# Two more taps multiplied by w2 before the sampling, in a deformable convolution on eight cores

**Profile.** One profiled execution on the slowest core, in us unless ns is written; L12 is line 12 of the kernel. 1 busy time (PEld: TensorE's weight loads), 2 busy tenths in 40 slices (PEclk: granted clock), 3 DMA queues, 4 the chain that ended last, 5 costly groups with the idle time before them and its releaser, 6 DMA issues.

```text
span 1244.9 us, 14707 instructions; the slowest of 8 cores (1222.8 to 1244.9 us)
## 1 busy us (share of the span) xinstructions
PE 1123.3 (90%) x5012; PEld 920.3 (74%) x5012; DVE 779.1 (63%) x1641; ACT 539.4 (43%) x1050; POOL 424.3 (34%) x421
## 2 busy tenths in 40 slices
PE   6899998767657978999998999999999999999993
PEld 4788877655546866887887887888888878888883
DVE  4433647444456865877867867887878764207665
ACT  5554533222324434545534544545554442216444
POOL 1501042321413544564554554563663620000000
PEclk9999999779878998999999999999999999999997
DMA  8999669999996856877967867887887844232203
GB/s 264 298 300 290 204 204 297 297 331 309 289 301 202 273 204 211 276 237 241 292 211 223 285 226 217 285 251 230 289 253 232 281 147 144 85 137 117 102 1 136
DMA packets 124723, 285.52 MB, mean 229 GB/s; under 512 B 13128, under 2 KB 54856, under 8 KB 123368
## 3 DMA queue, kind: packets, MB, share of 16 engines
q0 software_dynamic: 46496, 163.05, 40.8%
q1 hardware_dynamic: 70648, 107.89, 29.2%
q10 hardware_dynamic: 7504, 13.63, 2.9%
HBM read 213.78 MB, written 70.75 MB: 229 GB/s over the span
## 4 chain that ended last, share of the span: by engine, by line
PE 42%; DVE 12%; DMA 6%; issue 6%; another core or an unknown queue 2%; POOL 1%; ACT 1%; POOLq 0%; SPq 0%; DVEq 0%; ACTq 0%
PE bank L1662 8%; PE bank L1666 8%; PE bank L1667 8%; PE bank L280 6%; PE bank L278 6%; PE bank L279 6%; DMA g<-v,tbl 5%; DVE a L1073 3%; DVE a L1040 1%; DVE a L1043 1%; DVE ss L1073 1%; DVE z L1488 1%; DVE sl L1201 1%; DMA xf<-in_x 1%
## 5 line engine op out<-in xcount | busy, mean ns | idle before, releaser
L1662 PE MATMUL bank<-x1h,wlh 128*128 128x512 f32 x768 | 304.6, 397 | 6.5 <-DVE x1l L1216 6.5
L1667 PE MATMUL bank<-x1h,wll 128*128 128x512 f32 x768 | 301.3, 392 | 0.0
L1666 PE MATMUL bank<-x1l,wlh 128*128 128x512 f32 x768 | 301.1, 392 | 0.0
L718 ACT ACTIVATE g<-g,tbl 128x256 f32<-128x256 f32 x488 | 207.0, 498 | 185.0 <-DMA g<-v,tbl 124.7
L1073 DVE SCALAR_TENSOR_TENSOR a<-g,tbl,a 128x256 f32<-128x256 f32 x370 | 161.8, 480 | 68.6 <-DMA g<-v,tbl 67.9
L700 POOL DMA_INDIRECT g<-v,tbl x128 | 136.3, 1065 | 131.0 <-issue 38.3
L700 POOL DMA_INDIRECT g<-o_pixels,tbl x104 | 122.4, 1176 | 166.0 <-DVE ss L1073 44.1
L1662 PEld LDWEIGHTS bank<-x1h,wlh 128*128 128x128 f32 x768 | 145.9, 190 | 36.6 <-DVE x1l L1216 7.3
L704 POOL DMA_INDIRECT g<-v,tbl x112 | 119.7, 1069 | 153.2 <-DVE a L1043 71.0
L1667 PEld LDWEIGHTS bank<-x1h,wll 128*128 128x128 f32 x768 | 145.4, 189 | 30.9
L1666 PEld LDWEIGHTS bank<-x1l,wlh 128*128 128x128 f32 x768 | 145.5, 189 | 29.2
(11 more groups left out here) (185 smaller groups left out, 1920.9 us busy)
## 6 DMA issues: line engine op xcount, KB each, us to landing
v<-vb SPq DMA_DIRECT2D x112, 256.0 KB
xf<-in_x SPq DMA_DIRECT2D x64, 256.0 KB
xin<-in_x SPq DMA_DIRECT2D x31, 512.0 KB, 9.0
v<-vba SPq DMA_DIRECT2D x48, 256.0 KB, 5.0
o_pixels<-ob POOLq DMA_DIRECT2D x32, 256.0 KB, 7.1
t<-ts ACTq DMA_DIRECT2D x32, 256.0 KB
tb<-t SPq DMA_DIRECT2D x8, 1024.0 KB, 4.9
stage<-in_wl SPq DMA_DIRECT2D x12, 512.0 KB
```

What stands on the lines that cost most here:

```text
L718: ins = nc.scalar.activation(G[s][:, c, :], G[s][:, c, :], ACT.Copy, scale=TBL[p % 3][:, 1, t, w:w + 1])
L1662: ins = nc.tensor.matmul(out, wh, xh, start=k == 0, stop=False)
L1666: nc.tensor.matmul(out, wh, xl, start=False, stop=False)
L1667: return nc.tensor.matmul(out, wl, xh, start=False, stop=k == KIN - 1)
```

**Timings so far.**

| what | before |
| --- | --- |
| time, median of 3 runs | 1271.84 us (1255.48 to 1299.7) |
| the profiled execution: its own time | 1246.75 us |
| its span, slowest core (all cores) | 1244.9 us (1222.8 to 1244.9 us) |
| TensorE matmul busy | 1123.3 us, 90% |
| VectorE busy | 779.1 us, 63% |
| ScalarE busy | 539.4 us, 43% |
| GpSimd busy | 424.3 us, 34% |
| moved by DMA | 285.52 MB, mean 229 GB/s |

**Computes.**

```python
out = jax.nn.relu(bn(conv1x1(x, w1), g1, b1, m1, v1))        # 1024 -> 256 channels, 64x64 pixels
offset = conv3x3(out, w_off, b_off)                          # 18 offsets for each pixel
# deform_conv3x3: for each of 9 taps and each pixel, a position py, px from the offsets;
# the four pixels around it are gathered and weighted
sampled = gather(y0i, x0i) * ((1 - wy1) * (1 - wx1))[:, None] + gather(y0i, x0i + 1) * ((1 - wy1) * wx1)[:, None] \
        + gather(y0i + 1, x0i) * (wy1 * (1 - wx1))[:, None] + gather(y0i + 1, x0i + 1) * (wy1 * wx1)[:, None]
out = jnp.einsum('bckhw,ock->bohw', sampled, w.reshape(w.shape[0], C, K))
out = jax.nn.relu(bn(out, g2, b2, m2, v2))
x = jax.nn.relu(bn(conv1x1(out, w3), g3, b3, m3, v3) + x)    # 256 -> 1024 channels
# layer 1
t, p, g = (jnp.einsum('oc,bchw->bohw', W, x) for W in (Wt, Wp, Wg))   # 1024 -> 512 channels
...
```

**Modification.** Taps 6 and 7 become v taps, in a fourth group of v; the v stage has 64 steps instead of 48. Three of the four groups are stored twice instead of two of three, so that taps 4 and 5 now take one gather and taps 6 and 7 two. Chunks 1 to 7 keep one s tap (tap 8) of three; chunk 0 has the same five s taps as before. In the v stage 20 units (a tap of 256 pixels) are sampled instead of 22, at other steps; the scaled output o2 of chunk 0 is made at step 58 instead of behind the last step. The gathers of chunk 1 are no longer held back by the pace, and loads and splits of the weights of layer 1 lie at other steps.

```diff
-VT = 6
+VT = 8
 ST = TAPS - VT
 NVG = VT // 2
+V_FIRST = 4
...
-WIDE = 2
+WIDE = 3
...
 def s_taps(n):
-    return [*range(VT, TAPS)] + ([VT - 2, VT - 1] if n == 0 else [])
+    return [6, 7, 8, 4, 5] if n == 0 else [*range(VT, TAPS)]
...
-ORDER = ((0, 0), (0, 1), (0, 6), (1, 6), (0, 4), (0, 2), (0, 7), (1, 7), (0, 5), (0, 3), (0, 8), (1, 8), (1, 0), (1, 4), (1, 1), (1, 2), (1, 5), (1, 3))
+ORDER = ((0, 0), (0, 1), (0, 8), (1, 8), (0, 6), (0, 2), (0, 3), (0, 7), (0, 4), (0, 5), (1, 0), (1, 6), (1, 1), (1, 2), (1, 7), (1, 3), (1, 4), (1, 5))
...
-UNIT_LIST += [(p, 2 * j + i) for j in range(NVG - 1) for p in range(2) for i in range(2)]
+UNIT_LIST += [(p, 2 * j + i) for j in range(V_FIRST // 2) for p in range(2) for i in range(2)]
...
-F_STEPS = (16, 17, 19, 20, 22, 23, 25, 26, 28, 29, 30, 31, 32, 33, 36, 37, 38, 39, 41, 42, 44, 45)
+F_STEPS = (16, 18, 20, 22, 24, 26, 28, 30, 32, 34, 36, 38, 40, 42, 44, 46, 48, 50, 53, 56)
...
-T_S = ((18, 20), (21, 23), (24, 26), (27, 29), (30, 32))
-
-T_V = 43
-
-
-ENDS = [(5, 6, 8, 10, 11, 13, 14, 16, 18, 19, 20, 22)] * 2
+T_S = ((19, 21), (23, 25), (27, 29), (31, 33), (35, 37))
+
+T_V = 55
+
+O2_STEP = 58
+
+
+ENDS = [(4, 6, 8, 10, 11, 13, 14, 16, 18, 19, 20, 22), (5, 6, 8, 10, 11, 13, 14, 16, 18, 19, 20, 22)]
...
 def pace(u, i):
...
-    if u < ALONE:
+    if n < 2:
         return 0
...
-SPLIT_STEP = {1: 12, 2: 13, 3: 15, 4: 18, 5: 21, 6: 24, 7: 37, 8: 39, 9: 41}
+SPLIT_STEP = {1: 12, 2: 13, 3: 15, 4: 19, 5: 25, 6: 30, 7: 41, 8: 45, 9: 50}
 T_SPLITS = {g: w for w, g in SPLIT_STEP.items()}
-T_LOADS = {14: 4, 16: 5, 19: 6, 22: 7, 25: 8, 33: 9, 40: 10, 42: 11, 44: 12}
+T_LOADS = {14: 4, 16: 5, 21: 6, 27: 7, 33: 8, 43: 9, 52: 10}
...
-XF_STEP = 35
-P_SPLITS = {q: WL_STAGE + 4 + q for q in range(8)}
+XF_STEP = 56
+P_SPLITS = {0: (11,), 1: (12, 13), 2: (14,), 3: (15, 16), 4: (17,), 5: (18,)}
...
+            stage(11)
+            stage(12)
             for k in range(XF_SLOTS, KIN):
                 load_xf(0, k)
...
-                if g == STEPS - 1:
+                if g == O2_STEP:
                     o2(0)
                 v_evict(g)
...
-                    part = ix[:, 0:TILES, VT - 1]
+                    part = ix[:, 0:TILES, V_FIRST + 1:VT:2]
...
-            o2_low(0)
+                if g == O2_STEP:
+                    o2_low(0)
```

More of the change, by code:

```diff
@@ L687, in _ @@
                     load_tbl(2 * n + 1)
-                if n and at == 2 * VT and 2 * n + 2 < PAIRS:
+                if n and at == 12 and 2 * n + 2 < PAIRS:
                     load_tbl(2 * n + 2)
@@ L935, in _ @@
                         g_evict(KCP * c + q // 3)
-                    if c == 0 and q in P_SPLITS:
-                        split_high(P_SPLITS[q])
+                    for w in P_SPLITS.get(q, ()) if c == 0 else ():
+                        split_high(w)
                     p_gather(c, q, False)
@@ L1357, in _ @@
                         taylor(KCP * c + q // 3)
-                    if c == 0 and q in P_SPLITS:
-                        split_low(P_SPLITS[q])
+                    for w in P_SPLITS.get(q, ()) if c == 0 else ():
+                        split_low(w)
                     p_gather(c, q, False)
```

**After the run.** The kernel now needs 4.9% more time.

The changed kernel takes 1306.89 us (median of 4 runs, 1301.05 to 1316.18); the kernel before, measured again beside it, 1263.66 us. The ratio is 1.0493, with a 95% interval of 1.041 to 1.0575: slower, where no change was forecast. The ratios here, and the times given of an experiment, are of executions in which the cores of neither die were held up, so they can differ from what two medians would give.

What follows compares the result with a forecast made beforehand. The DMA engines were taken to bound the v stage, TensorE the chunk loop. The terms 47 - 38 - 4 - 7, about -2 us, gave 1268 us, range 1238 to 1294 us.

Steps and rivals of the forecast that it cites:

- a chunk loses 7.2 us, and six full chunks 43 us; with DMA and VectorE now closer to their limits I count 38: Chunk loop: two s taps less save TensorE 7.2 us a chunk, 43 us over six, counted as 38 us.
- a busy share of 90.5 in 95 us: Chunk loop: TensorE is the limit, busy 90.5 of 95 us, with DMA at 0.77.
- strongest rival: Chunk loop: 23 MB a chunk, 7 us less to hide them, half of 43 us back; about 1290 us; chance 0.18.
- The net 13.7 MB at about 307 GB/s cost 45 us: v stage: 16.8 MB of new stores less about 3 MB cost 45 us, taken as 47 us.
- about 3 MB leave the stage: v stage: two sampled units of 1 MB each and two weight blocks leave, about 3 MB.
- some 7 us from the gap behind the v stage: Gap behind the v stage: making o2 earlier takes some 7 us from it.
- isn't bound by TensorE: Chunk 0 of the loop: TensorE busy 34.5 of 48 us at its end; two more units, unpaced gathers, 4 us less.

**Why the prediction was wrong.**

The prediction said 1268 us, no change that counts: 47 us more in the v stage (the stage ahead of the loop, which multiplies w2 with every pixel and stores the products v) against 49 us won back, 38 of them in the chunk loop. The measured time was 1306.89 us, a ratio of 1.0493.

**The main cause.** The time that TensorE saved in the loop didn't exist as time of the kernel. Sampling a chunk (gathers issued by GpSimd and moved by DMA, weights on ScalarE and VectorE, sums on VectorE) takes about 89 us in the mean, and TensorE's 88.8 us a chunk lay right on top of it. With the products of two s taps (taps whose samples TensorE turns and multiplies with w2 chunk by chunk) left out of the kernel before, and nothing else changed, a chunk lost 5.4 us of TensorE's work and became 0.7 us shorter (89.7 to 89.0 us), with TensorE's wait for VectorE's folded sums up from 0.5 to 3.4 us. So the longer v stage stayed unpaid.

**The step that failed: "a chunk loses 7.2 us, and six full chunks 43 us; with DMA and VectorE now closer to their limits I count 38".** The first half is right: a chunk has 365 matmuls instead of 406, and TensorE is busy for about 83 us of it instead of 88.2. The second half took a busy share of 90.5 in 95 us to mean that TensorE alone sets the time, and allowed 5 us for DMA and VectorE. The six chunks together became 9.6 us longer, not 38 shorter. The very stretch that the 90.5 us were read from, on core 1, holds the sign of the second limit, a wait of TensorE for VectorE's sums (us in total, times, longest):

```profile
PE bank L1607 <- DVE sum L1110: 3.9, 1, 3.9
```

The prediction's strongest rival named the right place but the wrong size (half of the 43 us given back, 1290 us) and the wrong means: it spoke of the bytes to be hidden, but with sampling made lighter and the same bytes a chunk of the changed kernel ran in 83.1 us at a DMA share of 0.85, where one of 88.8 us had 0.82 before.

**Why a busy share didn't show the second limit.** In a chunk of 88.8 us of the kernel before VectorE was busy for 70.9 us, GpSimd 47.8, ScalarE 45.0; each looks free. But sampling goes through them in turn, over six gather slots (buffers that a gather fills and VectorE frees), and it stops where VectorE does the residuals, the additions behind the product with w3 that TensorE hands over (the expansion). In the changed kernel GpSimd's timeline shows it, with the wait before each gather in brackets:

```profile
623.14 0.95 POOL L705 DMA_INDIRECT g<-o_pixels,tbl  x1 [0.31 <-PE bank L1668]
635.67 1.33 POOL L709 DMA_INDIRECT g<-v,tbl  x1 [11.58 <-DVE a L1048]
...
642.79 1.03 POOL L705 DMA_INDIRECT g<-v,tbl  x1 [0.30 <-issue]
650.02 1.86 POOL L705 DMA_INDIRECT g<-v,tbl  x1 [6.20 <-DVE ss L1035]
```

All six slots are full, VectorE adds residuals as TensorE's expansion hands them over, and GpSimd stands for 11.58 us and then 6.20 us. The same gap, 11.3 us, is in a chunk of the kernel before. A chain with such a stop has a time of its own that no engine's busy share gives; what the stop alone costs was not tried. That this chain is the limit is shown from the other side too: with VectorE's weighted sums cut to a quarter of the channels the changed loop fell from 91.3 to 86.3 us a chunk, with 8 of 44 gathers a chunk saved to 88.4, with both to 83.9, within 2.2 us of TensorE's own work (88.8 us less 7.1 for the two s taps, 81.7).

**The part by which the loop became worse.** The kernel has a pace, which lets a gather start only after so many of TensorE's matmuls. With the pace taken from the gathers of the changed kernel, a chunk took 89.1 us instead of 91.3, so about 2 us of it come from gathers that are held until TensorE has done so many matmuls, while TensorE waits for what those gathers bring. After such a wait the matmuls start 0.43 us apart for a while instead of 0.23, the granted clock at its lower level; how the 2 us divide between the two was not separated. The pace is not the main cause: without it 89 us a chunk remain, against 81.7 of TensorE's own work.

**The v stage: right in kind, low by 9 us.** "The net 13.7 MB at about 307 GB/s cost 45 us", with 47 us for the stage. Its last product came 56.2 us later. The rate was right; the bytes were too few. From step 12 of the stage (a step is 256 pixels of one group of v) to its last product a core moved 57.3 MB before and 74.6 MB after (means of the cores), at 302 GB/s both times: 17.3 MB more, which is 57 us. Core 6 over that stretch, before and after:

```profile
172.00:358.20 186.20, 142.43 (x588) 112.73 (x588) 96.60 (x230) 53.77 (x93) 63.19 (x52) 0.89 1.01 310
171.00:416.30 245.30, 195.89 (x781) 153.42 (x782) 93.22 (x223) 72.84 (x128) 61.97 (x52) 0.90 1.03 305
```

The prediction let about 3 MB leave the stage, two sampled units (a tap of 256 pixels each) and two weight blocks. Only the weight blocks did, 0.9 MB. VectorE's sums of the two units left, but their gathers stayed: on every core GpSimd issued 44 gathers by the last product, before and after, and their bytes grew by 0.5 MB. The stores grew by 17.7 MB, 16.8 of new ones, and fewer were in flight behind the last product. That the stage is limited by bytes is shown: with 32 stores of 256 KB added to the kernel before, read by nobody, the stage ended 19.5 us later and the kernel was 2.0% slower (1.2 to 2.9%), with a DMA share of 1.00 to 1.07 from 200 to 390 us. The Trainium skill says on the page "DMA: Bandwidth & Descriptors", in "Issuing engines are not separate DMA queues", that transfers started by different engines run on the same 16 DMA engines and interleave. This case's traces agree: in that stretch of the kernel before, on core 6, the queue of the stores and loads, issued by SyncE, took 60.2% of the 16 engines' time and that of the gathers, issued by GpSimd, 40.6%, together all of it.

**o2 of chunk 0 earlier, and the first chunk of the loop: the gap went, the time didn't.** The prediction took "some 7 us from the gap behind the v stage" by making the scaled output o2 of chunk 0 earlier, and 4 us from the first chunk, which "isn't bound by TensorE" and whose gathers are no longer paced. The gap did go: the first matmul of the expansion came 8.7 us behind the last product of the v stage before, and directly behind it after. But the first chunk took 8.2 us more (103.5 to 111.7 us). From the last product of the v stage to the end of that chunk it is 113.1 us instead of 115.2, so 2 us were won and not 11. The gathers of the group of v that is stored last can't start before its stores have landed, as GpSimd on core 6 shows in the changed kernel:

```profile
423.04 0.95 POOL L709 DMA_INDIRECT g<-v,tbl  x1 [31.07 <-DMA v<-vb]
```

In the mean of the cores the first such gather starts 11.6 us behind the last product before and 6.7 us after, and from there to the end of the first chunk it is 103.6 and 106.4 us. With the 32 stores that nobody reads it started 24.9 us behind, the first chunk took 14.5 us more, and from that gather to the chunk's end it was 101.9 us. So this chunk was bound by sampling already, and an earlier start of TensorE there became waiting: its waits for the sums of the chunk's two halves rose from 9.6 to 23.7 us. What the two units more (20 instead of 18 for VectorE) add to the last 2.8 us was not tried. The remark that this chunk wasn't bound by TensorE should have been the warning for the others.

**What to carry to other kernels.**

Before work is taken off the busiest engine, ask what the loop would wait for next, and measure it: leave just that work out of the old kernel, change nothing else, and see how far the period falls. Look too for waits of the busiest engine in the old trace, however short. An engine at 95% of a loop says that it is one limit, not that there is no second one 1% below; a chain that passes through four engines and a few slots can be that limit with each of them idle for a fifth to a half of the time. Work that moves from a stage with two limits into a stage with one can be paid in full there and not given back here.

**What the runs showed of the hardware.**

A wait on TensorE costs more than its length: behind a stand of 8.27 us the matmuls of 512 columns started 0.43 us apart instead of 0.23, at a granted clock of 0.50; chunks of the changed kernel with such waits show 0.94 to 0.96 in the mean, and one of the kernel before without a wait 1.00. The DMA engines, at a share of 1.00 to 1.07, moved 281 to 326 GB/s in stretches of the v stages of these kernels.
